# Two hypergraph convolutions: the second weight turned on TensorE instead of loaded twice, and new orders of work

### What does this kernel compute?

```python
def hypergraph_conv(x, adj, W, b):
    H = (adj != 0)
    w = adj[:, 0, :]                       # first row, as edge weights
    xw = x @ W.T
    Dn = 1 / (H @ w)                       # 0 where H @ w is 0
    Be = 1 / H.sum(axis=1)                 # 0 where the sum is 0
    m = Be[:, :, None] * (H^T @ xw)
    return Dn[:, :, None] * (H @ m) + b

h = layer_norm(relu(hypergraph_conv(x, adj, W1, b1)), gamma, beta)
x = layernorm(x + hypergraph_conv(h, adj, W2, b2) + x)
# x: 32 x 256 x 256, adj: 32 x 256 x 256, W1: 512 x 256, W2: 256 x 512, all float32
```

### What was edited?

The second layout of W2 and its load are gone. VectorE forms gain = W2 * gamma / 2 with its row sums and the means, ScalarE takes the means off (`centre_gain`), and TensorE turns the 8 blocks of 128 x 128 (`turn_gain`) into the two banks of y_ps and o_ps, from which ScalarE cuts the high part and VectorE the low part. The first bias is loaded into one row of a cleared tile and spread over the partitions by a product with ones (`spread_b1`), then copied by ScalarE (`keep_b1`). The low part of the factor Be for graphs 1 to 3 is cut on GpSimd. Loads, and the lists of all engines, have new orders. Of the reordered lists only some places are shown.

```diff
-        w2t_in = sb("w2t_in", [P, HB, D + 1])
-        half_gamma = sb("half_gamma", [P, HB])
-        g = sb("g", [P, HB, D])
+        b_rows = sb("b_rows", [P, DH])
...
+        g_ps = (y_ps, o_ps)
...
         # SyncE
             load_w1(1)
             load_x(1)
-            sp.dma_start(b1_all[:], b1_b2[0:DH].partition_broadcast(P)).then_inc(b_loaded, 16)
             load_adj(2)
             load_x(2)
-            sp.dma_start(b2_in[:], b1_b2[DH:DH + D].partition_broadcast(P)).then_inc(b2_loaded, 16)
             load_adj(3)
             load_x(3)
             sp.dma_start(w2_in[:], w2).then_inc(w2_loaded, 16)
             sp.dma_start(gamma_all[:], gamma.partition_broadcast(P)).then_inc(gamma_loaded, 16)
             sp.dma_start(beta_all[:], beta.partition_broadcast(P)).then_inc(beta_loaded, 16)
-            sp.dma_start(w2t_in[:], w2t_gamma).then_inc(w2t_loaded, 16)
+            sp.dma_start(b2_in[:], b1_b2[DH:DH + D].partition_broadcast(P)).then_inc(b2_loaded, 16)
             store(0)
             store(1)
+            store(2)
             store_last(1)
-            store(2)
...
         # GpSimd
+            def cut_factor_lo(n):
+                pool.wait_ge(behi_made, n + 1)
+                pool.tensor_tensor(be_lo[:, n], be[:, n], read(be_hi[:, n]), ALU.subtract).then_inc(belo_made, 1)
...
         # ScalarE
+            def keep_b1():
+                act.wait_ge(b1_spread, 1)
+                act.activation(b1_all[:], z_ps[:, 1], ACT.Copy).then_inc(b1_kept, 1)
+            def centre_gain(b):
+                act.wait_ge(mean_made, 1)
+                act.activation(gain[:, b], gain[:, b], ACT.Identity,
+                               bias=minus_gain_mean[:, b:b + 1]).then_inc(centred, 1)
             def cut_g(b):
-                act.wait_ge(centred, B * (b + 1))
-                act.activation(g_hi[:, B * b:B * (b + 1)], g[:, B * b:B * (b + 1)], ACT.Copy).then_inc(ghi_made, 1)
+                act.wait_ge(g_turned, b + 1)
+                act.activation(g_hi[:, :, b * P:(b + 1) * P], g_ps[b][:], ACT.Copy).then_inc(ghi_made, 1)
+            act.wait_ge(rows_cleared, 1)
+            act.dma_start(b_rows[0:1], b1_b2[0:DH].partition_broadcast(1)).then_inc(b_loaded, 16)
             cut_row0(0, 0)
-            cut_x(0)
             cut_row0(0, 1)
             scale_edges_hi(0, 1)
             scale_edges_lo(0, 1)
+            cut_x(0)
...
         # VectorE
-            def centre_gain(h):
-                dve.wait_ge(w2t_loaded, 16)
-                dve.wait_ge(gamma_halved, 1)
-                dve.wait_ge(mean_turned, 1)
-                dve.scalar_tensor_tensor(out=g[:, h], in0=w2t_in[:, h, 0:D], scalar=half_gamma[:, h:h + 1],
-                                         in1=gain_mean_ps, op0=ALU.mult, op1=ALU.subtract).then_inc(centred, 1)
+            def gain_means():
+                dve.wait_ge(gain_made, B)
+                dve.tensor_scalar(minus_gain_mean[:], gain_sum[:], -1.0 / DH, None, ALU.mult).then_inc(mean_made, 1)
+            def cut_g(b):
+                dve.wait_ge(ghi_made, b + 1)
+                part = slice(b * P, (b + 1) * P)
+                dve.tensor_tensor(g_lo[:, :, part], g_ps[b][:], read(g_hi[:, :, part]),
+                                  ALU.subtract).then_inc(glo_made, 1)
+            dve.memset(b_rows[:], 0.0).then_inc(rows_cleared, 1)
...
             invert_counts(2)
+            cut_factor_hi(2)
             node_scale(1)
-            cut_factor_hi(2)
-            cut_factor_lo(2)
+            scale_z(0, 0)
             scale_edges_lo(2, 0)
-            scale_z(0, 0)
             scale_edges_lo(2, 1)
...
             out_stats(3, 1)
+            invert_roots(2)
             out_moments(3, 1)
-            invert_roots(2)
+            normalise_out(2, 0)
+            normalise_out(2, 1)
             invert_last_root(0)
-            normalise_out(2, 0)
             invert_last_root(1)
             normalise_last_out(1)
-            normalise_out(2, 1)
...
         # TensorE
+            def spread_b1():
+                pe.wait_ge(b_loaded, 16)
+                pe.matmul(z_ps[:, 1], ones[:], b_rows[:], start=True, stop=True).then_inc(b1_spread, 1)
-            def spread_mean():
-                for b in range(B):
-                    mm = pe.transpose(gain_mean_ps[:, b * P:(b + 1) * P], gain_mean_wide[:, b], ident[:])
+            def turn_gain(b):
+                pe.wait_ge(centred, b + 1)
+                for h in range(HB):
+                    mm = pe.transpose(g_ps[b][:, h // B, (h % B) * P:(h % B + 1) * P],
+                                      gain[:, b, h * P:(h + 1) * P], ident[:])
+                mm.then_inc(g_turned, 1)
             both_ways_lo(0, 1)
-            stay_warm(2)
+            spread_b1()
             gather_x_hi(0, 0)
-            stay_warm(1)
+            stay_warm(4)
             gather_x_lo(0, 0)
...
             gather_x_lo(1, 1)
+            both_ways_hi(2, 0)
+            both_ways_hi(2, 1)
             turn_hidden(0, 0)
-            both_ways_hi(2, 0)
             both_ways_lo(2, 0)
-            both_ways_hi(2, 1)
             both_ways_lo(2, 1)
...
+            hidden_lo(1, 1)
             both_ways_hi(3, 0)
+            turn_gain(0)
+            both_ways_lo(3, 0)
+            turn_gain(1)
             both_ways_hi(3, 1)
...
             gather_y_hi(2, 1)
+            gather_y_lo(2, 1)
             last_gather_y_hi(0, 0)
-            gather_y_lo(2, 1)
+            last_gather_y_hi(0, 1)
             last_gather_y_lo(0, 0)
-            last_gather_y_hi(0, 1)
             last_gather_y_lo(0, 1)
             last_gather_y_hi(1, 0)
+            last_gather_y_hi(1, 1)
             last_gather_y_lo(1, 0)
-            last_gather_y_hi(1, 1)
             last_gather_y_lo(1, 1)
```

More of the change, by code:

```diff
@@ L3, with hypergraph_kernel @@
 from contextlib import ExitStack
-def hypergraph_kernel(nc, x, adj_t, w1t, w2, w2t_gamma, b1_b2, gamma, beta, out):
+def hypergraph_kernel(nc, x, adj_t, w1t, w2, b1_b2, gamma, beta, out):
     f32 = mybir.dt.float32
@@ L47, in hypergraph_kernel @@
         gain_sum = sb("gain_sum", [P, B])
-        gain_mean_wide = sb("gain_mean_wide", [P, B, P])
-        w2t_in = sb("w2t_in", [P, HB, D + 1])
-        half_gamma = sb("half_gamma", [P, HB])
-        g = sb("g", [P, HB, D])
+        minus_gain_mean = sb("minus_gain_mean", [P, B])
         g_hi = sb("g_hi", [P, HB, D], f32r)
         g_lo = sb("g_lo", [P, HB, D], f32r)
+        b_rows = sb("b_rows", [P, DH])
         b2_in = sb("b2_in", [P, D])
@@ L118, in hypergraph_kernel @@
         o_ps = ps("o_ps", [P, B, D])
+        g_ps = (y_ps, o_ps)
         beta_w2_ps = o_ps[:, 0]
-        gain_mean_ps = y_ps[:, 0]
         t_of = [t_ps[:] if k % B == 0 or k <= B * 2 else s_ps[:, 0] for k in range(B * N)]
@@ L131, in hypergraph_kernel @@
         w2_loaded = sem("w2_loaded")
+        rows_cleared = sem("rows_cleared")
         b_loaded = sem("b_loaded")
+        b1_spread = sem("b1_spread")
+        b1_kept = sem("b1_kept")
         b2_loaded = sem("b2_loaded")
@@ L139, in hypergraph_kernel @@
         gain_made = sem("gain_made")
[L140 to L143, removed]
+        mean_made = sem("mean_made")
         centred = sem("centred")
+        g_turned = sem("g_turned")
         ghi_made = sem("ghi_made")
@@ L317, in cut_y @@
                                    ALU.subtract).then_inc(ylo_made, 1)
[L319 to L322, removed]
             def out_rstd(n):
@@ L346, in _ @@
             cut_row0(0)
+            cut_factor_lo(1)
             cut_row0(1)
@@ L350, in _ @@
             cut_x(1)
+            cut_factor_lo(2)
             cut_row0(2)
@@ L353, in _ @@
             cut_row0(3)
-            widen_mean(0)
-            widen_mean(1)
-            halve_gamma()
+            cut_factor_lo(3)
             cut_x(3)
-            cut_g(0)
-            cut_g(1)
             widen_beta(0)
+            widen_beta(1)
             make_skip(0)
-            widen_beta(1)
             hidden_rstd(0)
             make_skip(1)
+            cut_y(0, 0)
+            hidden_rstd(1)
+            cut_y(0, 1)
             make_skip(2)
-            cut_y(0, 0)
             make_skip(3)
-            cut_y(0, 1)
-            hidden_rstd(1)
-            hidden_rstd(2)
             cut_y(1, 0)
             cut_y(1, 1)
+            hidden_rstd(2)
+            out_rstd(0)
             hidden_rstd(3)
+            out_shift(0)
             cut_y(2, 0)
-            out_rstd(0)
-            out_shift(0)
             out_rstd(1)
@@ L519, in _ @@
             scale_edges_lo(0, 1)
-            cut_row0(1)
+            cut_x(0)
             cut_s(0, 0)
@@ L523, in _ @@
             scale_edges_hi(1, 0)
+            cut_row0(1)
             scale_edges_hi(1, 1)
@@ L526, in _ @@
             cut_a(0)
+            keep_b1()
             cut_s(1)
             cut_x(1)
+            cut_row0(2)
             scale_edges_hi(2, 0)
+            scale_edges_hi(2, 1)
             cut_x(2)
-            scale_edges_hi(2, 1)
```

(183 more changed lines are left out.)

### What did one profiled run look like?

The page is one execution under the profiler, slowest core; times in us unless marked ns, Lnnn a source line. Parts: engine busy times, 40 slices in busy tenths (PEclk is TensorE's granted clock), DMA queues, the critical chain, the costliest instruction groups (busy, mean ns, idle before and its releaser), DMA issues.

```text
span 58.0 us, 1130 instructions; the slowest of 8 cores (56.4 to 58.0 us)
## 1 busy us (share of the span) xinstructions
PE 48.7 (84%) x332; PEld 44.4 (77%) x332; DVE 44.9 (77%) x134; ACT 34.3 (59%) x84; POOL 31.0 (54%) x55
## 2 busy tenths in 40 slices
PE   3995988799739999999999999999999999991000
PEld 3994977687529899889869988999999999980000
DVE  0049899541989989999999999687998993789900
ACT  1818568250196969266893474991895064948800
POOL 4202108935009103927999699998746979830000
PEclk9999999999999999999999999999999999999995
DMA  0598789799999910000000000000000000044063
GB/s 0 143 310 278 120 225 122 54 236 312 324 270 355 380 51 6 0 0 0 0 0 0 0 6 0 11 0 0 0 0 0 0 6 0 11 178 184 0 219 143
DMA packets 3174, 5.71 MB, mean 99 GB/s; under 512 B 352, under 2 KB 992, under 8 KB 3168
## 3 DMA queue, kind: packets, MB, share of 16 engines
q1 hardware_dynamic: 2880, 5.38, 34.5%
q10 hardware_dynamic: 288, 0.26, 1.3%
HBM read 4.59 MB, written 1.05 MB: 97 GB/s over the span
## 4 chain that ended last, share of the span: by engine, by line
PE 60%; DMA 18%; DVE 9%; SPq 5%; issue 2%; DVEq 1%
DMA adj_in<-adj_t 18%; PE z_ps L891 17%; PE y_ps L891 15%; PE s_ps L891 9%; PE a_ps L891 6%; PE o_ps L891 6%; PE t_ps L977 5%; PE s_ps L977 2%; SPq L239 1%; SPq L236 1%; DVE HT L594 1%; DVE pre L662 1%; DVE bn_o L700 1%; DVE res L725 1%; DVE res L695 1%
## 5 line engine op out<-in xcount | busy, mean ns | idle before, releaser
L594 DVE TENSOR_SCALAR_CACHE_REDUCE HT<-adj_in 128x256 fp32r<-128x256 f32 x8 | 3.0, 416 | 5.6 <-DMA adj_in<-adj_t 5.6
L316 POOL TENSOR_TENSOR y_lo<-y_all,y_hi 128x256 fp32r<-128x256 f32 x8 | 5.9, 741 | 0.4 <-ACT y_hi L458 0.3
L897 PE MATMUL o_ps<-ones 128*128 128x128 f32 x24 | 5.2, 391 | 1.0 <-POOL ones L336 1.0
L662 DVE SCALAR_TENSOR_TENSOR pre<-z_ps,dn,b_all 128x512 f32<-128x512 f32 x8 | 5.9, 736 | 0.0
L304 POOL TENSOR_TENSOR HTb_lo<-adj_in,HTb_hi 128x2 fp32r<-128x2 f32 x4 | 0.9, 225 | 8.9 <-ACT HTb_hi L391 5.3
L396 ACT ACTIVATE HTb_hi<-HT,be_hi 128x256 fp32r<-128x256 f32 x7 | 3.4, 500 | 3.8 <-DVE be_hi L603 3.8
L458 ACT ACTIVATE y_hi<-y_all 128x256 fp32r<-128x256 f32 x8 | 3.3, 415 | 3.9 <-DVE y_all L686 3.9
L897 PEld LDWEIGHTS o_ps<-ones 128*128 128x128 f32 x24 | 4.8, 296 | 1.0 <-POOL ones L336 1.0
L891 PE MATMUL z_ps<-w1t_hi,a_hi 128*128 128x512 f32 x16 | 5.3, 410 | 0.0
L299 POOL TENSOR_TENSOR skip<-x_in,b_all 128x512 f32<-128x512 f32 x4 | 5.2, 1305 | 0.0
L891 PE MATMUL z_ps<-w1t_hi,a_lo 128*128 128x512 f32 x16 | 5.1, 400 | 0.0
(11 more groups left out here) (129 smaller groups left out, 156.9 us busy)
## 6 DMA issues: line engine op xcount, KB each, us to landing
x_in<-x SPq DMA_DIRECT2D x4, 256.0 KB, 7.8
adj_in<-adj_t SPq DMA_DIRECT2D x3, 256.0 KB, 9.5
out<-res SPq DMA_DIRECT2D x3, 256.0 KB, 2.5
w2t_in<-w2t_gamma SPq DMA_DIRECT2D x1, 514.0 KB, 9.7
w1t_in<-w1t SPq DMA_DIRECT2D x2, 256.0 KB, 5.5
w_in<-w SPq DMA_DIRECT2D x1, 512.0 KB, 9.5
b_all<-b_b SPq DMA_DIRECT2D x1, 256.0 KB, 9.5
gamma_all<-gamma SPq DMA_DIRECT2D x1, 256.0 KB, 9.3
```

Of the source, the lines that this page charges most:

```text
L316: pool.tensor_tensor(y_lo[:, n, b], y_all[:, n % RING, b], read(y_hi[:, n, b]), ALU.subtract).then_inc(ylo_made, 1)
L594: dve.tensor_scalar(HT[:, n, e], adj_in[:, n, e], 0.0, FEW, ALU.not_equal, ALU.add, accum_out=counts[:, n, e:e + 1]).then_inc(ht_made, 1)
L662: dve.scalar_tensor_tensor(out=pre[:, n % RING, b], in0=z_ps[:, b], scalar=dn[:, n, b:b + 1], in1=b1_all[:], op0=ALU.mult, op1=ALU.add).th ...
L897: pe.matmul(o_ps[:, 0, 0:P], ones[:], ones[:], start=True, stop=True)
```

### What were the times without the change?

| what | value |
|---|---|
| time, median of 3 runs | 60.26 us (59.88 to 61.02) |
| time of the profiled execution | 59.86 us |
| its span, slowest core | 58.0 us (cores 56.4 to 58.0) |
| TensorE busy | 48.7 us (84%) |
| VectorE busy | 44.9 us (77%) |
| ScalarE busy | 34.3 us (59%) |
| GpSimd busy | 31.0 us (54%) |
| chain that ended last, by engine | PE 60%; DMA 18%; DVE 9% |
| chain, largest lines | DMA adj_in 18%; PE z_ps 17%; PE y_ps 15% |

### What was predicted before the run?

TensorE was taken to bound the kernel from about 17 us, and the third adjacency block before that. The sum 0.1 + 0.66 - 0.9 - 0.7, about 0.85 us less, gave 59.4 us, range 58.3 to 60.5.

### Did it help?

The kernel now needs 2.9% less time.

| what | before | after |
|---|---|---|
| time, median | 60.64 us (4 runs, 59.88 to 63.48) | 59.30 us (4 runs, 58.50 to 60.27) |
| ratio to before, 95% interval | | 0.971 (0.961 to 0.980) |
| profiled execution | 59.86 us | 58.50 us |
| its span, slowest core | 58.0 us | 56.6 us |
| TensorE busy | 48.7 us | 49.1 us |

The kernel became 2.9% faster.

The account below looks back on a forecast made before the run.

Parts of the forecast that it names:

- The early part: Before about 17 us: third adjacency block lands some 0.9 us sooner, gaining about 0.9 of TensorE's 1.32 us idling.
- the product of ones: With three more warm-ups, falls where TensorE was waiting anyway; priced at 0.1 us of cost.
- The second layout's load: 514 KB load of W2, last in the load queue and on no path; leaving it out gives nothing by itself.
- The turns: TensorE's bound stretch: eight gain turns add two times 0.44 us, two mean turns save 0.22; net 0.66 us more.
- The end: Kernel's end: 256 KB store ahead of a 128 KB one, normalising reordered, last products regrouped; 0.7 us of gain.
- The way to the other side: Early products: ScalarE's added work and warm-ups delay them, new turns stall; about 61.2 us; chance 0.11 for over 2% slower.

### Why the prediction came out near, with three terms off

**The main cause.** The kernel is 2.9% faster because TensorE's full stretch, its work almost without a gap up to the last product, begins earlier on the cores that ended last: at 15.60 us and not 16.88 on the slowest, 1.28 of the 1.4 us by which the span fell. Two late inputs had held it back, on different cores. On two cores, the slowest among them, the third adjacency block came late behind the spreads of the biases, and VectorE stood 1.64 and 1.50 us for it. On four others the edges of the first graph came late behind the copy of x on ScalarE; TensorE stood 0.54 to 2.13 us for them and then ran at half rate up to some 10 us (four empty products in 1.05 us and not 0.61). With the bias spreads alone put back into the changed kernel, the ratio to the kernel before rose from 0.971 to 0.990 (0.980 to 0.999). With the copy of x alone put back, nine of ten executions took 60.04 us or more and one 58.50 (the changed kernel: 58.50 to 60.27), and in the profiled execution the four late cores were those at half rate. With these two causes alone removed in the kernel before, the ratio was 0.984 (0.974 to 0.993). The rest lies in the other orders; which of them is not shown. What the title names, the turning of W2, is a cost that was paid for.

**The early part, forecast at 0.9 us of gain less 0.1 for the product of ones.** The mechanism was right and the size was not: 1.28 us on the slowest core. The step looked at the slowest core alone. Only two of eight cores were late by the block; had that alone been mended, the four cores at half rate could have been expected to stay at 57.2 to 57.4 us. The forecast saw neither this second delay nor that the reorder on ScalarE bore on it. The product of ones and the warm-ups weren't measured by themselves; TensorE still stands 0.52 us near 9.8 us in the changed kernel, behind them.

**The second layout's load, forecast as worth nothing by itself.** With it put back last in the queue, the fastest execution took 58.48 us against 58.50 in the changed kernel, and in a profiled execution the six cores that reached the full rate early spanned 56.0 to 56.8 us against 55.9 to 56.6. This agrees as far as it goes; the other two cores stayed at half rate longer, and whether the load has a part in that is open.

**The turns, forecast at 0.66 us net.** The price is right: making each of the eight turns twice added 0.87 us between the first turn and the last product. But the stretch did not grow by 0.66. On core 0 it went from 34.99 us (15.80 to 50.79) to 35.38 (15.62 to 51.00), by 0.39; on the slowest cores it went from 35.52 to 35.38. The new orders gave the rest back; which of them did is not shown.

**The end, forecast at 0.7 us of gain.** This step failed. From the last product to the end of the span 5.60 us passed on the slowest core before (52.40 to 58.0) and 5.62 after (50.98 to 56.6). The 51.7 us that the forecast took for the end of the last product is that of the last one on the chain of waits; TensorE went on to 52.40. Two paths end together there, and neither became shorter by much: behind the last product SyncE's last store was issued after 2.74 us before and 2.68 now, ScalarE's, which ends the chain now, after 2.72 and 2.80. The step took the gap between 2.5 and 1.7 us to landing for a gain, but the 128 KB stores that go last now took 2.2 and 2.4 us.

**The way to the other side**, early products pushed back until the early gain is lost, did not come about: no core of the changed kernel's profile waits over 0.72 us for its first edges.

That the median of 59.30 us came so near to 59.4 is in part luck. In the profiled spans the end term was 0.7 us too large, the early term about 0.5 too small, and the turns, forecast at 0.66 us, cost nothing net on the slowest cores; these errors partly cancel. By the ratio the kernel gained 2.9%, twice the 1.4% that was forecast, and the greater chance (0.51) stood on a change within 2%.

### What carries over to other kernels?

When cores of one program end at different times, read the delay of each core and not of the slowest alone: two different ones can hide behind one maximum, and the worth of mending one is the distance to the next. On an engine that works in order, put what waits for a later load behind what is ready, and count what lies ahead of each needed block in the load queue. Behind a stand of TensorE, look at the rate of its next products before pricing the stand by its length. Before counting on a shorter last step, look for a second path that ends at the same moment.

### What did the runs show of the hardware?

A short stand of TensorE near its start can cost more than its length. With the copy of x ahead of the edges, two instructions that take 1.02 us at the full rate took 1.91 us, and core 1 with 1.09 us of idling ended 1.6 us later than core 6 with 1.41. On core 1 the warm-ups had not yet brought the full rate (their last six, from 4 us on, took 1.19 us); on core 5 they had (0.66 us), and after 2.27 us of idling the granted clock went to 0.50, the 1.2 GHz level, from 8 to 10 us. On cores 6 and 7 of the kernel before it did the same after 1.90 and 2.13 us. Five more warm-ups, which kept TensorE busy until near the coming of the edges, brought the median from 60.48 to 59.22 us, with all eight cores of the profiled execution at the full rate. "TensorE: Matmul & The Clock Gate" of the Trainium skill, in Part 1: The HAM clock gate, says that the throttled state is the default and that activity releases it. The trace agrees: on core 1 TensorE worked at the lower rate from its first product at 0.98 us to some 10 us.

How long a stand is harmless cannot be read from these runs: cores with 0.65 us of idling went either way, at full rate in the changed kernel and at half rate with the second layout's load put back.

The granted clock does not always show it. On the same core 1 it reads 1.00 from 6 to 10 us while the products take twice as long:

```profile
6.00:8.00 2.00, 1.72 (x8) 1.75 (x9) 1.60 (x6) 0.59 (x3) 0.09 (x1) 1.00 0.79 181
8.00:10.00 2.00, 2.00 (x5) 0.97 (x5) 1.63 (x8) 1.56 (x5) 0.35 (x2) 1.00 1.00 315
```

These are busy times of TensorE, its weight loads, VectorE, ScalarE and GpSimd, then the granted clock, the DMA share and GB/s, with x ahead of the edges. The duration of an instruction of known shape is the surer sign. The Trainium skill's "TensorE: Matmul & The Clock Gate", under Seeing it yourself, warns that the recorded clock events are not to be trusted one by one; this trace bears it out.
